# Placing gathered fields by stream transposes in an eight-core recommendation kernel

## The edit

The rest of four tiles (a group) is gathered in two gathers, in such an order that one stream transpose puts it into `x0`; the three VectorE steps on the rest (transpose, mask, mask and add) go. The transpose of a tile's first 32 fields reads its block twice and writes it twice, at field 0 and at field 39, which makes the ring copy; `x0` is 71 fields wide instead of 58. W2 comes in five transfers, one for each chunk, instead of twenty. The low part of W1 is made by VectorE instead of GpSimd. ScalarE splits W2's chunk 1 behind the first pairs and chunk 2 behind x1. The matmuls that fill TensorE's time before the first products no longer read the identity but a tile of ones that VectorE sets, 28 of 512 columns, and start as soon as it is set. The mask columns go.

```diff
@@ -54,6 +54,7 @@
 PAIR_CHUNKS = FULL_CHUNKS + 1
 QUADRANT = 32
 RING_FIELDS = M + SHIFTS - 1
+X0_COLS = M + BLOCK
 PIECES = [slice(0, 4), slice(4, PAIR_CHUNKS)]
...
@@ -77,10 +78,10 @@
 X2_RING = 4
 W2_CHUNK_BANKS = 2
 W2_CHUNKS = BANKS // W2_CHUNK_BANKS
-W2_PIECES = 4
-
-POOL_FIRST = [("rows", 0), ("rows", 1), ("rows", 2), ("w1", 0), ("w2", 0),
-              ("rows", 3), ("w2", 3), ("w2", 4), ("rows", 4)]
+HELD_FROM = W2_CHUNKS
+
+POOL_FIRST = [("rows", 0), ("rows", 1), ("rows", 2), ("w2", 0), ("rows", 3),
+              ("w2", 3), ("w2", 4), ("rows", 4)]
 W2_LOW_AT = {1: 0, 2: 1}
...
@@ -112,7 +113,7 @@
 FOLD_AT = [14, 26, 36, 46, 58, 66, 76]
 SUM_AT = [24, 45, 47, 67, 67, 78]
-WARM_UP, WARM_ON, WARM_ON2 = 45, 5, 1
+WARM_UP, WARM_ON = 28, 4
 WARM_LAST, WARM_P2 = 14, 3
...
@@ -134,7 +135,8 @@
     B = out.shape[0]
     TILES = B // TILE_ROWS
     UNITS = TILES // TILES_IN_UNIT
-    GATHERS = TILES * BLOCK_ROWS + UNITS
+    GROUPS = TILES // TILES_IN_GROUP
+    GATHERS = (TILES + GROUPS) * BLOCK_ROWS
     N1, N2 = w_top1.shape[1], w_top2.shape[1]
     T1, T2 = N1 // P, N2 // P
     CTX = ctx_t.shape[0]
...
@@ -336,9 +330,10 @@
             sp.dma_start(sel[:], sel_rows).then_inc(sel_in, 16)
             sp.dma_start(b2_rows[:], b2.rearrange("(a s) -> a s", a=1).broadcast_to([P, S])).then_inc(bias_in, 16)
             for c in range(W2_CHUNKS):
-                for piece in range(W2_PIECES):
-                    cols = w2_piece(c, piece)
-                    sp.dma_start(w2_f[:, cols], w2_t[:, cols]).then_inc(w2_in[c], 16)
+                if c == HELD_FROM:
+
+                    sp.wait_ge(rows_in[0], 16 * BLOCK_ROWS)
+                sp.dma_start(w2_f[:, w2_cols(c)], w2_t[:, w2_cols(c)]).then_inc(w2_in[c], 16)
             sp.wait_ge(rows_in[LAST], 16 * BLOCK_ROWS)
             sp.dma_start(wt1[:], w_top1[0:2 * P, :].rearrange("(t p) n -> p t n", p=P)).then_inc(top_in, 16)
...
@@ -369,21 +364,16 @@
                     in_offset=bass.IndirectOffsetOnAxis(ap=row_idx[:, n:n + 1], axis=0)).then_inc(arrived, 16)
             def gather_tile(t):
-                if t % TILES_IN_UNIT == 0:
-                    u = t // TILES_IN_UNIT
-                    gather(TILES * BLOCK_ROWS + u, rest_in[u])
+                if t % TILES_IN_GROUP == 0:
+                    g = t // TILES_IN_GROUP
+                    for i in range(BLOCK_ROWS):
+                        gather((TILES + g) * BLOCK_ROWS + i, rest_in[g])
                 for i in range(BLOCK_ROWS):
                     gather(t * BLOCK_ROWS + i, rows_in[t])
             for step, n in POOL_FIRST:
                 if step == "rows":
                     gather_tile(n)
-                elif step == "w1":
-
-                    pool.wait_ge(w1_done, 1)
-                    pool.wait_ge(w1_hi_done, 1)
-                    nc.gpsimd.tensor_tensor(w1_lo[:], w1_sum[:, 0:FULL_CHUNKS, :],
-                                            w1_hi[:, 0:FULL_CHUNKS, :].bitcast(F32), ALU.subtract).then_inc(w1_lo_done, 1)
                 else:
                     pool.wait_ge(w2_hi_done, n + 1)
...
@@ -533,14 +523,19 @@
                     nc.tensor.transpose(bank[:, 0:P], ident_f[:], ident_f[:])
+            def warm_up(count):
+
+                for _ in range(count):
+                    nc.tensor.matmul(x1_bank[:], warm[:, 0:P], warm[:], start=True, stop=True)
+
+            pe.wait_ge(warm_set, 1)
+            warm_up(WARM_UP)
             pe.wait_ge(ident_in, 16)
-            keep_warm(x1_bank, WARM_UP)
             turn(0, 0)
             turn(0, 1)
-            keep_warm(x1_bank, WARM_ON)
+            warm_up(WARM_ON)
             turn(1, 0)
             turn(1, 1)
-            keep_warm(x1_bank, WARM_ON2)
             pe.wait_ge(w1_hi_done, 1)
             layer1(0, 0, 1)
             for t, piece in pieces_for("turn", BEFORE):
...
@@ -595,7 +590,7 @@
         @block.scalar
         def _(act):
             def split_w2(c):
-                act.wait_ge(w2_in[c], 16 * W2_PIECES)
+                act.wait_ge(w2_in[c], 16)
                 nc.scalar.activation(w2_hi[:, w2_cols(c)], w2_f[:, w2_cols(c)], ACT.Copy).then_inc(w2_hi_done, 1)
             def pairs_high(t, piece):
...
@@ -655,13 +650,13 @@
             act.wait_ge(w1_done, 1)
             nc.scalar.activation(w1_hi[:], w1_sum[:], ACT.Copy).then_inc(w1_hi_done, 1)
             split_w2(0)
-            split_w2(1)
             pairs_high(0, 0)
             pairs_high(0, 1)
             pairs_high(1, 0)
             pairs_high(1, 1)
+            split_w2(1)
+            x1_high(0)
             split_w2(2)
-            x1_high(0)
             for t in range(TILES):
                 tile(t)
...
@@ -679,43 +674,24 @@
                 dve.wait_ge(w2_hi_done, c + 1)
                 split_w2_low(nc.vector, c).then_inc(w2_lo_done[c], 1)
+            def place_rest(g):
+
+                dve.wait_ge(rest_in[g], 16 * BLOCK_ROWS)
+                tiles = slice(g * TILES_IN_GROUP, (g + 1) * TILES_IN_GROUP)
+                first = (TILES + g) * BLOCK_ROWS
+                nc.vector.transpose(x0[:, tiles, BLOCK:BLOCK + REST_FIELDS],
+                                    gathered[:, first:first + BLOCK_ROWS, :]).then_inc(rest_placed, 1)
+
             def place_x0(t):
+                dve.wait_ge(rest_placed, t // TILES_IN_GROUP + 1)
                 dve.wait_ge(rows_in[t], 16 * BLOCK_ROWS)
-                nc.vector.transpose(x0[:, t, 0:BLOCK], gathered[:, t * BLOCK_ROWS:(t + 1) * BLOCK_ROWS, :]
-                                    ).then_inc(x0_placed, 1)
-
-            def turn_rest(u):
-
-
-                n = TILES * BLOCK_ROWS + u
-                dve.wait_ge(rest_in[u], 16)
-                nc.vector.transpose(both_rests[:, u, :], gathered[:, n:n + 1, :].broadcast_to([P, BLOCK_ROWS, D])
-                                    ).then_inc(rest_step, 1)
-
-            def take_first_rest(u):
-
-                dve.wait_ge(rest_step, 3 * u + 1)
-                dve.wait_ge(sel_in, 16)
-                nc.vector.tensor_scalar(first_rest[:, u, :], both_rests[:, u, 0:REST_COLS], is_row[0], None, ALU.mult
-                                        ).then_inc(rest_step, 1)
-
-            def place_rest(u):
-
-                dve.wait_ge(rest_step, 3 * u + 2)
-                tiles = slice(u * TILES_IN_UNIT, (u + 1) * TILES_IN_UNIT)
-                nc.vector.scalar_tensor_tensor(
-                    out=x0[:, tiles, BLOCK:BLOCK + REST_FIELDS],
-                    in0=both_rests[:, u, REST_COLS:2 * REST_COLS].rearrange("p (t f) -> p t f", f=REST_FIELDS),
-                    scalar=is_row[1],
-                    in1=first_rest[:, u, :].rearrange("p (t f) -> p t f", f=REST_FIELDS), op0=ALU.mult, op1=ALU.add
-                ).then_inc(rest_step, 1)
-
-            def wrap_x0(t):
-
-                dve.wait_ge(x0_placed, t + 1)
-                dve.wait_ge(rest_step, 3 * (t // TILES_IN_UNIT + 1))
-                nc.vector.tensor_copy(x0[:, t, M:RING_FIELDS], x0[:, t, 0:RING_FIELDS - M]).then_inc(x0_done, 1)
+                fields = x0[:, t, :]
+                rows = gathered[:, t * BLOCK_ROWS, :]
+                nc.vector.transpose(
+                    bass.AP(tensor=fields.tensor, offset=fields.offset, ap=[fields.ap[0], [M, 2], [1, BLOCK]]),
+                    bass.AP(tensor=rows.tensor, offset=rows.offset, ap=[rows.ap[0], [0, 2], [1, BLOCK]])
+                ).then_inc(x0_done, 1)
             def multiply_pairs(t):
...
@@ -787,13 +763,9 @@
                 for c in units_for(W2_LOW_AT, slot):
                     split_w2(c)
                 for other, _ in pieces_for("x0", slot):
-                    u = other // TILES_IN_UNIT
-                    if u > 1 and other % TILES_IN_UNIT == 0:
-                        turn_rest(u)
-                        take_first_rest(u)
-                        place_rest(u)
+                    if other % TILES_IN_GROUP == 0:
+                        place_rest(other // TILES_IN_GROUP)
                     place_x0(other)
-                    wrap_x0(other)
                 for other, _ in pieces_for("product", slot):
                     multiply_pairs(other)
                 for other, piece in pieces_for("low", slot):
...
@@ -833,6 +805,7 @@
                                                            op0=ALU.mult, op1=ALU.add).then_inc(acc_done, 1)
+            nc.vector.memset(warm[:].bitcast(F32), 1.0).then_inc(warm_set, 1)
             for i in range(2):
                 nc.vector.memset(prod[i][:, PAIRS:PAIR_CHUNKS * P], 0.0).then_inc(pads_zeroed, 1)
             nc.vector.memset(ctx_sb[:], 1.0).then_inc(ctx_ones_set, 1)
...
@@ -846,26 +819,21 @@
             dve.wait_ge(w1_in, 32)
             nc.vector.tensor_tensor(w1_sum[:], w1_sum[:], w1_other[:], ALU.add).then_inc(w1_done, 1)
-            turn_rest(0)
-            take_first_rest(0)
             place_rest(0)
             place_x0(0)
-            wrap_x0(0)
             multiply_pairs(0)
             dve.wait_ge(w1_hi_done, 1)
```

(27 more changed lines are left out.)

## The program it belongs to

```python
e = jnp.stack([tbl_f[ids[:, f]] for f in range(39)], axis=1)       # (512, 39, 16)
x1 = relu(einsum('bhd,bmd,shm->bsd', e, e, W1) + b1[None, :, None])    # 128 outputs
x2 = relu(einsum('bhd,bmd,shm->bsd', x1, e, W2) + b2[None, :, None])   # 128 outputs
z = concatenate([x1.sum(-1), x2.sum(-1)], axis=-1)
h = relu(concatenate([z, dense_ctx], axis=1) @ W_top1 + b_top1)
y = relu(h @ W_top2 + b_top2) @ W_top3
```

## The kernel as it stood

| what | before |
|---|---|
| time, median of 3 runs (lowest to highest) | 120.83 us (120.75 to 120.87) |
| profiled execution: span of the slowest core | 119.5 us (eight cores 116.5 to 119.5) |
| busy: TensorE / VectorE / ScalarE / GpSimd | 97.2 / 96.8 / 67.0 / 75.6 us |
| chain that ended last | VectorE 57%, TensorE 22%, issue 10%, DMA 7% |

### One profiled run, no edit

The page is one execution under the profiler, slowest core; times in us unless marked ns, Lnnn a source line. Parts: engine busy times, 40 slices in busy tenths (PEclk is TensorE's granted clock), DMA queues, the critical chain, the costliest instruction groups (busy, mean ns, idle before and its releaser), DMA issues.

```text
span 119.5 us, 1721 instructions; the slowest of 8 cores (116.5 to 119.5 us)
## 1 busy us (share of the span) xinstructions
PE 97.2 (81%) x500; PEld 81.5 (68%) x500; DVE 96.8 (81%) x247; ACT 67.0 (56%) x213; POOL 75.6 (63%) x53
## 2 busy tenths in 40 slices
PE   0499109998549996996999599599999999999992
PEld 0499009985427975684878386489888886887991
DVE  1004899889999999999999999999949999998101
ACT  4003603649409948698395499488499866730010
POOL 1788995007984999498989567637929978930000
PEclk9999985599999999999999999999999999997555
DMA  1879996000000000000100038100000000000000
GB/s 25 153 204 260 218 208 173 0 0 0 3 2 11 3 0 6 0 0 5 8 0 0 6 96 218 54 0 5 0 5 0 0 0 0 0 5 3 0 0 0
DMA packets 5550, 5.00 MB, mean 42 GB/s; under 512 B 1363, under 2 KB 5011, under 8 KB 5540
## 3 DMA queue, kind: packets, MB, share of 16 engines
q1 hardware_dynamic: 4900, 4.72, 15.4%
q0 software_dynamic: 640, 0.17, 2.0%
HBM read 4.88 MB, written 0.00 MB: 41 GB/s over the span
## 4 chain that ended last, share of the span: by engine, by line
DVE 57%; PE 22%; issue 10%; DMA 7%; POOL 2%; ACT 0%; DVEq 0%
DVE sums L832 21%; DVE x_sum L770 9%; DVE prod L730 6%; DMA gathered<-table,row_idx 6%; DVE x L718 6%; PE x_bank L472 4%; DVE pair_lo L747 4%; PE y_banks_S L583 3%; DVE w_lo L296 3%; PE y_banks_V L442 2%; POOL gathered L367 2%; DMA idx_in<-idx 2%; DVE first_rest L700 1%; PE y_banks_S L525 1%; PE turn_bank L442 1%
## 5 line engine op out<-in xcount | busy, mean ns | idle before, releaser
L649 ACT ACTIVATE scaled<-y_banks_S,x 128x128 f32<-128x128 f32 x176 | 48.7, 395 | 5.5 <-PE y_banks_S L525 4.9
L832 DVE SCALAR_TENSOR_TENSOR sums<-y_banks_V,x,sums 128x128 f32<-128x128 f32 x116 | 31.8, 340 | 0.6 <-PE y_banks_V L525 0.5
L393 POOL TENSOR_TENSOR pool_sum<-scaled 128x1024 f32<-128x1024 f32 (+1 forms) x8 | 18.1, 2268 | 10.0 <-ACT scaled L649 9.9
L367 POOL DMA_INDIRECT gathered<-table,row_idx x20 | 21.2, 1061 | 4.8 <-issue 3.8
L520 PE MATMUL y_banks_S<-w_hi,x_hi 128*128 128x512 f32 x45 | 18.9, 421 | 1.9 <-DVE w_lo L296 1.6
L393 POOL TENSOR_TENSOR pool_sum<-pool_sum,scaled 128x1024 f32<-128x1024 f32 (+1 forms) x8 | 15.9, 1989 | 4.4 <-ACT scaled L649 3.9
L525 PE MATMUL y_banks_S<-w_hi,x_lo 128*128 128x512 f32 x45 | 17.8, 395 | 0.0
L521 PE MATMUL y_banks_S<-w_lo,x_hi 128*128 128x512 f32 x45 | 17.7, 393 | 0.0
L533 PE MATMUL x_bank<-ident_f 128*128 128x128 f32 x65 | 11.6, 354 | 4.8 <-DMA ident_f<-ident 4.8
L520 PE MATMUL y_banks_V<-w_hi,x_hi 128*128 128x512 f32 (+1 forms) x35 | 13.9, 397 | 0.5 <-DVE sums L832 0.5
L533 PEld LDWEIGHTS x_bank<-ident_f 128*128 128x128 f32 x65 | 10.7, 189 | 4.8 <-DMA ident_f<-ident 4.8
(11 more groups left out here) (73 smaller groups left out, 149.5 us busy)
## 6 DMA issues: line engine op xcount, KB each, us to landing
w_f<-w_t SPq DMA_DIRECT2D x16, 128.0 KB, 5.2
wt<-w_top SPq DMA_DIRECT2D x2, 512.0 KB
w_sum<-w_a SPq DMA_DIRECT2D x1, 448.0 KB, 5.8
w_other<-w_b SPq DMA_DIRECT2D x1, 448.0 KB, 6.7
w_f<-w_t SPq DMA_DIRECT2D x4, 112.0 KB
gathered<-table,row_idx POOLq DMA_INDIRECT x20, 2.7
ident_f<-ident SPq DMA_DIRECT2D x1, 64.0 KB, 3.5
b_rows<-b SPq DMA_DIRECT2D x1, 64.0 KB
```

Source lines behind the costliest of these rows:

```text
L367: nc.gpsimd.indirect_dma_start(out=gathered[:, n, :], out_offset=None, in_=table, in_offset=bass.IndirectOffsetOnAxis(ap=row_idx[:, n:n + ...
L393: nc.gpsimd.tensor_tensor(to, one, other, ALU.add).then_inc(pool_step, 1)
L649: last = nc.scalar.activation(to[:, f * S:(f + 1) * S], y_bank["S"][n % RING["S"]][:, f * S:(f + 1) * S], ACT.Copy, scale=x0[:, t, first + ...
L832: nc.vector.scalar_tensor_tensor(out=acc, in0=y, scalar=x, in1=b2_rows[:] if start else acc, op0=ALU.mult, op1=ALU.add).then_inc(acc_done, 1)
```

## On the chip

Run time went down by 3.1%.

The changed kernel takes 117.15 us (median of four runs, 116.78 to 118.19), against 120.85 us before; the ratio is 0.969, with a 95% interval of 0.963 to 0.975. That is 3.7 us less, where 7.5 us were forecast. The profiled execution took 118.19 us; its slowest core spans 116.4 us, the other seven 112.7 to 113.8 us.

The account below looks back on a forecast made before the run. The opening waits for the first pair products, and VectorE, held by GpSimd, sets the pace later until TensorE becomes the limit. 120.8 - 2.0 - 5.5 = 113.3 us, between 109.8 and 117.0 us in eight cases of ten.

Parts of the forecast that it names:

- the opening: Up to the first pair products: tile 0 placed at about 14.3 us instead of 17.1 us; 2.0 us won net.
- later: About 34 to 87 us: TensorE becomes the limit; its 5.0 us waits for products and 0.5 us smaller waits are won.
- What bounds the kernel: Opening waits for pair products, VectorE copies held while GpSimd computes (4.20 us, not 0.18); VectorE sets pace 34 to 87 us.
- What the change takes away: VectorE loses three held kinds, 12.6 us; wider transposes and W1's low part give back about 1 us each.
- The other side: Gathers queue behind all of W2, tile 0 placed near 20.5 us, GpSimd's hold passes on: 124.2 us; slower given 0.06.

## Review

### Why the forecast had the sign right and twice the size

Forecast were 120.8 us less 2.0 us in the opening and 5.5 us later, 113.3 us; measured were 117.15 us, so 3.7 us less instead of 7.5 us. Both terms came out short, by about as much each. On the slowest cores of the two traced executions, which span 119.5 and 116.4 us, the stretch up to the end of tile 3's products became 0.3 us longer and the rest 3.4 us shorter, so the terms miss by 2.3 and 2.1 us. (The traced execution of the changed kernel is the longest of its four, so the spans differ by less than the times.) Two causes lie behind it. W2's five transfers held up the gathers of the core placed last: with four of the five held back until tile 0's rows are in, the kernel took 114.6 us. And the time that VectorE's copies and masks lost to GpSimd was not theirs to give: most of it passed to the next instructions of VectorE that GpSimd holds, the products and the folds, so that VectorE became 4.8 us shorter where the forecast's count comes to 10.6 us.

**What bounds the kernel: right.** The forecast read the ring copy of 4.20 us, 0.18 us by itself, as held while GpSimd computes. With the last two low parts of W2 moved from GpSimd to VectorE, tile 3's products fell from 5.12 to 1.04 us, so the hold is GpSimd's, and on products as on copies.

The Trainium skill states the mechanism (page "SBUF — State Buffer", section "Who interferes with whom"): an instruction of VectorE with two inputs in SBUF contends with one of GpSimd that reads SBUF, a copy or scalar operation in a two-port mode contends with GpSimd as well, and whichever issues first blocks the other fully. The traces agree on what is held: copies, products and the last step of the folds are held by 2 us and more, while transposes (0.19 to 0.25 us) and the sums that read PSUM (0.34 us before and after) keep their time beside a busy GpSimd. They do not bear out the order by the recorded starts: the copy of 4.20 us starts at 12.88 us, before the first of the two subtractions that it waits for:

```profile
13.20 1.82 POOL L385 TENSOR_TENSOR w_lo<-w_sum,w_hi 128x768 fp32r<-128x768 f32 x1
```

**What the change takes away: the step that failed later.** The forecast took all 12.6 us of copies and masks as won, less 2 us of new work, so 10.6 us, and with them all of TensorE's 5.0 us of waiting for products and 0.5 us of smaller waits. (Its split of the 12.6 us, 4.7 in the opening and 7.5 behind it, leaves 0.4 us over, which its sum does not use.) VectorE became 4.8 us shorter, 96.8 to 92.0 us. By the shortest of each kind (copy 0.18, mask steps 0.23, product pair 1.12, fold step 0.23, low part 1.21 us), the held time in copies, masks, products, fold steps and low parts was some 16 us before and some 12.5 us after: 3 us of it vanished, the rest changed places. The products grew from 10.5 to 17.3 us and the fold steps from 4.9 to 6.1 us, while the low parts on VectorE shrank from 4.3 to 2.4 us. With the ring copied again by VectorE the products gave 4.3 us back to the copies. With most of GpSimd's additions left out the products and folds shrank by 7.6 us and the kernel by 5.6 us, to 111.54 us.

**The opening: 2.0 us forecast, nothing won on the core that counts; the other step that failed.** A placed tile at 14.3 us was forecast instead of 17.1 us (2.8 us less, of which the sum took 2.5 us, minus 0.5 us for W1's low part). Eight cores placed it at 13.6 to 17.2 us, 14.8 us in the middle. On seven of them the first products began at 13.9 to 16.1 us, where all eight had begun at 16.7 to 18.3 us before; on the eighth, the slowest of the traced execution, they began at 17.51 us against 17.11 us on the slowest core before. What made it late are W2's transfers, all started by 10.3 us: with chunks 1 to 4 held until tile 0's rows are in, the last core places it at 12.5 us. With W2 in twenty transfers it is placed by 14.7 us, but the time stays at 117.45 us. On the core placed last GpSimd's subtraction of W2's first chunk then holds the products; on the slowest the granted clock was 0.56 from 104 us on. Whether the fourth gather by itself costs anything was not tried; the first two were already in only at 16.39 us.

**Later: 5.5 us forecast, 3.4 us measured.** On the slowest cores, from the end of tile 3's products to the end of the span, 85.1 us before (34.4 to 119.5) became 81.7 us (34.7 to 116.4). A part of that is the clock of the last matmuls, granted 0.65 there before and 0.87 after from 104 us on; two cores whose clock there was 0.91 before and three with 0.96 to 0.97 after show 82.3 us and 79.6 to 80.4 us, so 1.9 to 2.7 us. The forecast step was half right: TensorE's waits for products did fall from 5.0 to 1.4 us. But its wait before tile 3's first transposes rose from 1.8 to 2.9 us, behind the held products of tile 3, and the clock behind it was 0.83 of full from 34 to 44 us where it had been 1.00. That the longer wait lowers the clock is not shown: two of the eight cores waited the same 2.9 us and kept 1.00, and before the change two cores with waits of 1.0 and 0.9 us had 0.76 and 0.77.

The change also moved W1's low part, the order of ScalarE's splits and the matmuls ahead of the first products; none of these was run alone.

**The other side.** The strongest way to a slower kernel was named: gathers behind W2, and the hold passed on. Both came true, smaller: 17.2 us instead of 20.5 us on the core placed last, and the later stretch still won 3.4 us instead of nothing. It was priced as an extreme and not as the likely case, which is why the range, 109.8 to 117.0 us, ends just below the measured 117.15 us.

### What to carry to other kernels

When an operation takes twenty times its usual duration because another engine holds it, its excess belongs to the holder: before counting it as won, look which operation of the same engine comes next and whether it can be held as well. Shorten or move the holder, or put beside it operations that the trace never shows held. Here moving two of GpSimd's subtractions to VectorE gave 1.0 us, and leaving out most of GpSimd's additions, whose sums the result needs, 5.6 us; the whole change, which removed held copies and masks, gave 3.7 us. And where the slowest of eight cores is the metric, size a step that hangs on a transfer by the last core, not by the one in the trace.

### What the runs showed of the hardware

How long an instruction was held did not follow its own size: a multiplication of 24 columns, 0.17 us by itself, took 2.74 us beside a subtraction of GpSimd, and a copy of 19 columns 4.20 us beside two. A transpose of 64 columns, which reads its 32 columns twice and writes them twice, took 0.24 us where one of 32 columns took 0.21 us, beside a busy GpSimd too. Gathers of 64-byte rows behind W2's five transfers took up to 11.8 us from issue to landing on the slowest core and up to 9.7 us on another, 2.2 us at the least; before, behind W2's twenty transfers, up to 8.8 us. With four of W2's five transfers held back tile 0 was placed within 2.1 us on all cores (10.4 to 12.5 us) instead of 3.6 us.
